# Queries of a gated-expert attention made from gated tokens, summed over experts in PSUM

**Trace summary.** How to read it: one execution, slowest core, us unless ns; L and a number is a source line. 1 busy time by engine, 2 the same in 40 slices (tenths; PEclk the granted TensorE clock), 3 DMA queues, 4 the chain that set the end, 5 groups by cost and what they waited for, 6 DMA issues and landing times.

```text
span 1524.3 us, 24129 instructions
## 1 busy us (share of the span) xinstructions
PE 1390.7 (91%) x8983; PEld 920.4 (60%) x8983; DVE 1178.4 (77%) x2064; ACT 554.6 (36%) x1230; POOL 838.8 (55%) x590
## 2 busy tenths in 40 slices
PE   4578899999999899999999899999999899998987
PEld 1377555774567555774567555774567555774465
DVE  6847777878877977878877977787878877878743
ACT  1221212642155312642165312642155312640164
POOL 0245276565656575566656575655656576543622
PEclk8689999999999999999999999999999999999999
DMA  9620020203020120203020120203020120200000
GB/s 307 189 66 11 24 61 0 57 12 90 1 56 2 44 58 1 56 12 90 1 56 2 45 57 1 57 12 90 0 57 1 39 63 1 57 1 8 0 2 8
DMA packets 35989, 64.45 MB, mean 42 GB/s; under 512 B 4305, under 2 KB 21922, under 8 KB 35234
## 3 DMA queue, kind: packets, MB, share of 16 engines
q1 hardware_dynamic: 31728, 51.13, 12.7%
q10 hardware_dynamic: 2610, 8.63, 1.6%
q0 software_dynamic: 1536, 3.15, 0.7%
HBM read 52.15 MB, written 10.75 MB: 41 GB/s over the span
## 4 chain that ended last, share of the span: by engine, by line
PE 71%; DVE 18%; issue 4%; ACT 4%; POOL 2%; ACTq 1%; DMA 0%; SPq 0%; DVEq 0%; POOLq 0%
PE bank L1239 23%; PE bank L1277 8%; PE bank L1285 8%; PE bank L1300 7%; DVE vb L1480 3%; PE bank L1126 3%; DVE yg L1746 3%; PE bank L1253 3%; PE bank L1074 2%; PE bank L1197 2%; PE bank L1144 2%; PE bank L1188 2%; PE bank L1177 1%; POOL lp L692 1%; DVE nmax L1724 1%
## 5 line engine op out<-in xcount | busy, mean ns | idle before, releaser
L1239 PE MATMUL bank<-wqkv_s,x2T 128*128 128x512 f32 x960 | 452.1, 600 | 9.4 <-DVE yg L1704 5.8
L1239 PEld LDWEIGHTS bank<-wqkv_s,x2T 128*128 128x128 f32 x960 | 170.4, 191 | 175.6 <-issue 139.0
L1704 DVE TENSOR_TENSOR yg<-bank,sg 128x512 f32<-128x512 f32 x336 | 221.3, 682 | 67.6 <-PE bank L1239 36.3
L1724 DVE TENSOR_REDUCE nmax<-bank 128x1 f32<-128x512 f32 x256 | 169.7, 679 | 103.9 <-PE bank L1277 103.9
L957 ACT ACTIVATE pr<-bank,nmax 128x512 f32<-128x512 f32 x256 | 175.9, 687 | 65.9 <-DVE nmax L1724 64.2
L848 ACT ACTIVATE pt<-bank 128x512 f32<-128x512 f32 x256 | 153.0, 598 | 112.2 <-PE bank L1285 110.2
L765 POOL TENSOR_TENSOR vv<-vv,yg 128x512 f32<-128x512 f32 x88 | 111.4, 1266 | 119.4 <-DVE yg L1704 112.4
L1285 PE MATMUL bank<-ident,pr 128*128 128x128 f32 x1024 | 165.8, 285 | 1.5 <-DVE yg L1746 1.5
L1277 PE MATMUL bank<-kT,qT 64*128 64x256 f32 x1024 | 146.1, 404 | 13.6 <-ACT pr L957 11.1
L1285 PEld LDWEIGHTS bank<-ident,pr 128*128 128x128 f32 x1024 | 109.0, 141 | 76.2 <-issue 57.3
L1300 PE MATMUL bank<-pt,vv 128*64 128x128 f32 x2048 | 140.2, 279 | 7.7 <-ACT pt L848 7.7
(11 more groups left out here) (264 smaller groups left out, 2338.0 us busy)
## 6 DMA issues: line engine op xcount, KB each, us to landing
vb<-v_scratch SPq DMA_DIRECT2D x32, 512.0 KB, 5.9
rb<-r_scratch SPq DMA_DIRECT2D x32, 512.0 KB, 7.3
wqkv_s<-in_wqkv_dram ACTq DMA_DIRECT2D x1, 3840.0 KB, 13.3
xr<-in_x_dram SPq DMA_DIRECT2D x8, 256.0 KB, 10.2
v_scratch<-vb SPq DMA_DIRECT2D x8, 256.0 KB, 2.0
r_scratch<-rb SPq DMA_DIRECT2D x8, 256.0 KB, 2.0
xTp<-xT_scratch SPq DMA_DIRECT2D x8, 256.0 KB, 9.9
out_dram<-x SPq DMA_DIRECT2D x8, 256.0 KB, 2.3
```

The source lines that it names most:

```text
L1239: pe.matmul(bk[:, :], x2T[:, t * P:(t + 1) * P], wqkv_s[:, kind, e, :], start=True, stop=True)\
L1704: dve.tensor_tensor(gated(c).rearrange("p (h d) -> p h d", h=H), YB.bank(f"y{c}")[:, :].rearrange("p (h d) -> p h d", h=H), g5[:, t, 1 if ...
L1724: dve.tensor_reduce(nmax[:, a:a + 1], YB.bank(f"s{a}")[:, :], X, ALU.max, negate=True)\
```

**Old kernel.**

- time, median of 3 runs: 1521.68 us (1521.11 to 1526.23)
- the profiled execution: 1526.17 us, span 1524.3 us
- mean granted TensorE clock: 0.975
- TensorE matmul busy: 1390.7 us (91%)
- VectorE busy: 1178.4 us (77%)
- GpSimd busy: 838.8 us (55%)
- ScalarE busy: 554.6 us (36%)
- DMA: 64.45 MB, mean 42 GB/s
- chain that ended last: TensorE 71%, VectorE 18%, ScalarE 4%, issue 4%, GpSimd 2%

**Computes.**

```python
B, T, DIM = (4, 128, 128)
H, E, DH, K = (8, 5, 64, 3)
...
ss_g = ss * ms
sd_g = sd * md
q5 = (x @ Wq).reshape(b, t, H, E, DH)
kv = (x @ Wkv).reshape(b, t, 2, H, E, DH)
k5, v5 = (kv[:, :, 0], kv[:, :, 1])
q = jnp.einsum('bthed,bthe->bhtd', q5, sd_g)
k = jnp.einsum('bthed,bthe->bhtd', k5, ss_g)
v = jnp.einsum('bthed,bthe->bhtd', v5, ss_g)
attn = jax.nn.softmax(jnp.einsum('bhid,bhjd->bhij', q * scale, k), axis=-1)
out = jnp.einsum('bhij,bhjd->bihd', attn, v)
```

**Modification.** Queries are no longer computed token by token and transposed. The tokens' normalised rows are transposed once more into a PSUM bank (`x2`), which stays there for the chunk phase. The query gates are transposed to rows (40 rows of 512 tokens), stored to DRAM, and for each of 20 steps (pair of heads, expert) two of these rows are spread by DMA over all 128 partitions, into one of five slots in buffers that attention uses later. VectorE multiplies the tokens of the bank by both rows (1024 elements), and TensorE multiplies the two products with the two heads' weights, 64 columns each, into the lower and upper half of one bank, where the five experts are summed. Key and value chunks come first and query steps are put between them in eight blocks of two or three; the banks that rotate for the chunks are three instead of four. The plan of the first layer's stages is shifted accordingly (its lines are left out here).

```diff
...
-TAKES = (2, 4)
-TURNED = tuple(e for e in range(E) if e + 1 not in TAKES)
...
-G_LAG, Q_LAG, S_LAG, K_LAG = 1, 3, 2, 5
+NSTEP = HP * E
+G_LAG, S_LAG, K_LAG, GT_AT = 1, 2, 5, 3
+NSLOT = 5
...
+KV_ORDER = ((KEY, 0), (KEY, 1), (VALUE, 0), (KEY, 2), (VALUE, 1), (KEY, 3), (VALUE, 2), (VALUE, 3))
+Q_BLOCKS = ((12, 3), (15, 2), (18, 3), (21, 2), (25, 3), (28, 2), (32, 3), (35, 2))
+def chunks():
+    kv = [(t, kind, e) for kind, t in KV_ORDER for e in range(E)]
+    out, made, j = [], {}, 0
+    for k, c in enumerate(kv):
+        for n in [n for at, n in Q_BLOCKS if at == k]:
+            for i in range(n):
+                made.setdefault(len(out) - n, []).append(j)
+                out.append((j // E, QUERY, j % E))
+                j += 1
+        out.append(c)
+    assert j == NSTEP
+    return out, made
+CHUNKS, MADE_AT = chunks()
 def chunk_kind(c):
-    return c // (KINDS * E), (KEY, QUERY, VALUE)[c // E % KINDS], c % E
+    return CHUNKS[c]
+def ring_place(c):
+    n = sum(1 for k in range(c) if CHUNKS[k][1] != QUERY)
+    return n + 1 if n >= GT_AT else n
+def step_of(c):
+    return CHUNKS[c][0] * E + CHUNKS[c][2]
+LAST_ON_O = max(c for c in range(NCHUNK) if CHUNKS[c][1] != QUERY and ring_place(c) % 3 == 2)
...
             if s[0] == "chunk" and k < NCHUNK:
-                y_units.append((f"y{k}", "dve", k % 4))
-            if s[0] == "chunk" and 0 <= k - Q_LAG < NCHUNK and chunk_kind(k - Q_LAG)[1:] == (QUERY, E - 1):
-                t_units.append((f"q{chunk_kind(k - Q_LAG)[0]}", "act", 0))
+                if k == GT_AT:
+                    y_units.append(("gt", "act", GT_AT % 3))
+                if chunk_kind(k)[1] != QUERY:
+                    y_units.append((f"y{k}", "dve", ring_place(k) % 3))
+                if chunk_kind(k)[1:] == (QUERY, E - 1):
+                    t_units.append((f"q{chunk_kind(k)[0]}", "act", 0))
             if s[0] == "chunk" and 0 <= k - K_LAG < NCHUNK and chunk_kind(k - K_LAG)[1:] == (KEY, E - 1):
                 t_units.append((f"k{chunk_kind(k - K_LAG)[0]}", "act", 1))
             if s[0] == "att" and k < NATT and k % 2 == 0:
-                y_units += [(f"s{a}", "act", (0, 1, 3)[a % 3]) for a in (k, k + 1)]
+                y_units += [(f"s{a}", "act", (3, 0, 1)[a % 3]) for a in (k, k + 1)]
...
+        def step_done(j):
+            c, e = divmod(j, E)
+            return TB.filled(f"q{c}") if e == E - 1 else (tr_part, at(tr_part) + c * (E - 1) + e + 1)
+        def slot_of(j):
+            k = j % NSLOT
+            if k == NSLOT - 1:
+                return pr[:, 0:2, :].rearrange("p a b -> p (a b)")
+            return pt[:, 2 * k:2 * k + 2, :, :].rearrange("p a b c -> p (a b c)") if k < 2 else yg[:, (k - 2) * 2 * T:(k - 1) * 2 * T]
         def adds_before(c):
@@ -492,13 +536,12 @@
         def gated(c):
             t, kind, e = chunk_kind(c)
-            if kind == QUERY:
-                s = q_before(c) % 3
-                return yg[:, s * CW:(s + 1) * CW]
             if e == 0:
                 return k_or_v_sum(t, kind)
             s = adds_before(c) % 3
-            return pr[:, 2, :] if s == 2 else yg[:, (3 + s) * CW:(4 + s) * CW]
+            return yg[:, 2048:2048 + CW] if s == 0 else pr[:, 1 + s, :]
+        gT = xn2[0:H * E, :, :].rearrange("p a b -> p (a b)")
...
+            def gates_in(j):
+                c, e = divmod(j, E)
+                two = gt_d[now[0]].rearrange("(c j e) t -> c e j t", j=2, e=E)[c, e]
+                sp.dma_start(slot_of(j).rearrange("p (j t) -> p j t", j=2), two.unsqueeze(0).broadcast_to((P, 2, T)))\
+                  .then_inc(gx_in[j % NSLOT], 16)
+            def l1_chunk(n):
+                if n == GT_AT:
+                    sp.wait_ge(*YB.was_read("gt"))
+                    sp.dma_start(gt_d[now[0]], gT).then_inc(gt_sent, 16)
+                    sp.wait_ge(gt_sent, at(gt_sent) + 16)
+                    for j in range(NSLOT):
+                        if now[0] > 0 and j == 0:
+                            sp.wait_ge(pv_done, at(pv_done))
+                        if now[0] > 0 and j == 2:
+                            sp.wait_ge(*TB.filled(f"z{NT - 1}", 1))
+                        if j == NSLOT - 1:
+                            sp.wait_ge(st_ready, at(st_ready) + 1)
+                        gates_in(j)
+                if n < NCHUNK and chunk_kind(n)[1] == QUERY and step_of(n) + NSLOT < NSTEP:
+                    sp.wait_ge(*step_done(step_of(n)))
+                    gates_in(step_of(n) + NSLOT)
...
+                bk = open_(YB, "x2")
+                for t in range(NT):
+                    mm = pe.transpose(bk[:, t * P:(t + 1) * P], xn2[:, t, :], ident[:, :])
+                mm.then_inc(y_fill, 1)
...
-                if n < NCHUNK:
+                if n == GT_AT:
+                    bk = open_(YB, "gt")
+                    pe.wait_ge(gates_ready, at(gates_ready) + 2)
+                    g4 = sg[:, :].rearrange("p (t k n) -> p t k n", t=NT, k=2)
+                    for t in range(NT):
+                        mm = pe.transpose(bk[0:H * E, t * P:(t + 1) * P], g4[:, t, 1, :], ident[:, :])
+                    mm.then_inc(y_fill, 1)
+                if n < NCHUNK and chunk_kind(n)[1] != QUERY:
                     t, kind, e = chunk_kind(n)
                     bk = open_(YB, f"y{n}")
                     if n == 2 and now[0] > 0:
                         pe.wait_ge(o_read, at(o_read))
                     pe.matmul(bk[:, :], x2T[:, t * P:(t + 1) * P], wqkv_s[:, kind, e, :], start=True, stop=True)\
                       .then_inc(y_fill, 1)
-                c = n - Q_LAG
-                if 0 <= c < NCHUNK and chunk_kind(c)[1] == QUERY and chunk_kind(c)[2] in TURNED:
-                    t, _, e = chunk_kind(c)
-                    u = f"q{t}"
-                    bk = open_(TB, u) if e == TURNED[0] else TB.bank(u)
-                    if e in TAKES:
-                        pe.wait_ge(q_add, at(q_add) + takes_before(c + 1))
+                if n < NCHUNK and chunk_kind(n)[1] == QUERY:
+                    c, _, e = chunk_kind(n)
+                    j = step_of(n)
+                    bk = open_(TB, f"q{c}") if e == 0 else TB.bank(f"q{c}")
+                    if j + 1 < NSTEP:
+                        pe.wait_ge(qx_mul, at(qx_mul) + j + 1)
                     else:
-                        pe.wait_ge(y_dve, YB.was_read(f"y{c}")[1])
-                    src = gated(c)
-                    for p_ in range(HP):
-                        mm = pe.matmul(bk[:, p_ * P:(p_ + 1) * P], src[:, p_ * P:(p_ + 1) * P], ident[:, :],
-                                       is_transpose=True, start=(e == TURNED[0] and p_ == 0), stop=(e == E - 1),
-                                       skip_group_check=True)
+                        pe.wait_ge(*YB.was_read("x2"))
+                    for hp in range(2):
+                        h = 2 * c + hp
+                        mm = pe.matmul(bk[hp * DH:(hp + 1) * DH, :], wqkv_s[:, QUERY, e, h * DH:(h + 1) * DH],
+                                       slot_of(j)[:, hp * T:(hp + 1) * T], start=(e == 0), stop=(e == E - 1))
                     mm.then_inc(t_fill if e == E - 1 else tr_part, 1)
...
+                for j in MADE_AT.get(n, ()):
+                    if j == 0:
+                        dve.wait_ge(*YB.filled("x2"))
+                    dve.wait_ge(gx_in[j % NSLOT], at(gx_in[j % NSLOT]) + 16 * (j // NSLOT + 1))
+                    xg2 = slot_of(j).rearrange("p (j t) -> p j t", j=2)
+                    dve.tensor_tensor(xg2, YB.bank("x2")[:, :].unsqueeze(1).broadcast_to((P, 2, T)), xg2, ALU.mult)\
+                       .then_inc(qx_mul if j + 1 < NSTEP else x2_read, 1)
                 c = n - G_LAG
-                if not 0 <= c < NCHUNK:
+                if not 0 <= c < NCHUNK or chunk_kind(c)[1] == QUERY:
                     return
                 t, kind, e = chunk_kind(c)
                 if c == 0:
                     dve.wait_ge(gates_ready, at(gates_ready) + 2)
-                if kind == QUERY:
-                    old = [k for k in range(c) if chunk_kind(k)[1] == QUERY]
-                    if len(old) >= 3:
-                        ot, _, oe = chunk_kind(old[-3])
-                        if oe == E - 1:
-                            dve.wait_ge(*TB.filled(f"q{ot}"))
-                        elif oe in TURNED:
-                            dve.wait_ge(tr_part, at(tr_part) + sum(1 for k in old[:-2] if chunk_kind(k)[2] in TURNED[:-1]))
-                        else:
-                            dve.wait_ge(q_add, at(q_add) + takes_before(old[-3]) + 1 + (oe in TAKES))
-                elif e == 0:
+                if e == 0:
                     if kind == KEY and t >= 2:
                         dve.wait_ge(*TB.filled(f"k{t - 2}"))
                 elif adds_before(c) >= 3:
@@ -1703,14 +1780,8 @@
                 dve.wait_ge(*YB.filled(f"y{c}"))
                 dve.tensor_tensor(gated(c).rearrange("p (h d) -> p h d", h=H),
```

(53 more changed lines are left out.)

**Outcome.** Faster: a run takes 1.0% less time than it did.

The changed kernel takes 1507.66 us (median of 6 runs, 1502.39 to 1513.19) against 1522.51 us before: a ratio of 0.9895, 95% interval 0.9868 to 0.9921, so 15 to 16 us faster where 18 us slower was forecast. The profiled execution has a span of 1500.6 us and lies at the fast end of its runs.

What follows compares the result with a forecast made beforehand. The prediction took TensorE to bound the chunk phase, which comes eight times. 8 x (0.3 us more work + about 2 us of waits) gave some 18 us more than 1522.51 us: 1540 us, range 1495 to 1595.

Steps and rivals of the forecast that it cites:

- What bounds the place: Chunk phase: TensorE sets the pace, busy 23.01 of 25 us at its start, VectorE 18.54 and GpSimd 18.71.
- The pair's cost: Query steps on TensorE: a pair of half-width matmuls over 512 columns takes 1.09 us, replacing a 0.86 us query matmul.
- The sum for TensorE: TensorE's query work per batch: 22.4 us before, 22.7 us after, new transposes included, so nothing won.
- New waits of about 2 us per sequence: Chunk phase: 2 to 4 us of new waits expected per batch, entered in the sum as about 2.
- Key and value chunks that come without queries between them: First 12 chunks: GpSimd's adds take 13 us against 10.3 us of TensorE, with rings three deep, so new waits.
- Late loads: Query steps: each fetches 512 KB, 5.9 us to land, five slots ahead; a late one stalls VectorE and TensorE together.
- VectorE's multiply: Query steps on VectorE: multiplying 1024 elements instead of 512 takes near 1.2 us, while 8 adds are lost.
- The other side: Chunk phase: pairs overlap nearly fully at 0.86 us, loads land in time, 4.3 us a batch won, 1487 us; faster 0.28.

**Why the prediction was wrong.**

The prediction was 1540 us, slower; the changed kernel takes 1507.66 us, 1.05% faster (ratio 0.9895, 0.9868 to 0.9921).

**Main cause.** TensorE sets the pace, and the change gave it both less work and fewer waits. From a sequence's first chunk to that of the next, with the granted clock at 1.00, it was 171.4 us before and 167.8 us after; TensorE's busy time in it fell from 162.90 to 161.29 us, and the rest, its waits, from 8.5 to 6.5 us. Over all such sequences the length was 171.1 to 171.4 us before and 167.8 to 168.6 after, and the waits fell by 1.4 us in the mean. The forecast was 0.3 us more work and about 2 us more waits per sequence. The work is shorter because a pair of half-width matmuls side by side takes 0.91 to 0.94 us, little more than one query chunk (0.86 us), and replaces the chunk and the turnings. The waits are fewer under the shifted plan of the first layer's stages. Three runs show this. With the pair kept from running side by side, a step took 1.75 us and the kernel 1626.4 us, 120 us more. With 2.6 us of transposes per sequence taken out of the kernel before and nothing else, it took 1511.16 us (ratio 0.9910, 0.9882 to 0.9939). With the old plan put back on GpSimd, TensorE and VectorE, the new query path took 1534.33 us: TensorE's waits were 10.5 us in a sequence, and nothing was gained.

**What bounds the place: right.** It was said that TensorE sets the pace of the chunk phase, and the run with the pair kept apart confirms it: 16.4 us more work per sequence made the sequence 15 to 16 us longer.

**The pair's cost, put at 1.09 us: wrong, the first of two terms that failed.** It was scaled by four columns to one from attention's half-width product, 16 records of 128 columns in 1.09 us. Two errors lie in that. 1.09 us was the length of the group, with the tail that overlaps the next matmul; from its start, 802.77 us, to the next start it was 1.03 us, 0.064 us a record:

```profile
803.80 0.66 PE L1285 MATMUL bank<-ident,pr 128*128 128x128 f32 x4
```

And only the part that goes with the columns may be multiplied. A full-width record of 512 columns takes 0.43 us (0.86 us for two), so half of it, for two at a time, is 0.215; eight such records took 1.77 us from start to next start, 0.221 each. The excess over half is 0.006 us a record, and 0.010 us for 128 columns (0.064 against half of 0.108): it does not grow with the columns. So an estimate from the rows of the kernel before, 4 x (0.215 + 0.010), gives 0.90 us a pair. The sum for TensorE, which was said to come out even (22.4 against 22.7 us), comes out at 22.4 against 19.4 by these parts. In the busy time of a whole sequence only 1.6 of these 3.0 us are left: over all 20 pairs the mean is 0.94 us, and other matmuls of the phase, moved by the plan, take a little longer; why they do is not shown.

The Trainium skill, TensorEngine Tiling (Array Packing), Key Properties, says that different tiles can load weights and multiply in parallel, and its table of theoretical speedup allows up to 2 times. The trace agrees: 1.75 us a step with both heads in one half of the bank, 0.91 to 0.94 us in two halves, 1.9 times.

**New waits of about 2 us per sequence: wrong, the second and larger term.** They were forecast as added; instead TensorE's waits fell, from 8.2 to 8.9 us per sequence before to 6.5 to 7.7 us after, 1.4 us in the mean. Key and value chunks that come without queries between them were expected to make TensorE wait for GpSimd's sums. In the first 25 us of the phase GpSimd is busy 19.73 us where it was 15.71, but TensorE's idle time before chunk matmuls fell from 9.4 to 3.5 us in the whole execution. Late loads were expected to stall VectorE and TensorE: VectorE idled 3.1 us for them in all. With 15 of the 20 loads of a sequence left out, a sequence was 167.5 us long in the median against 168.3, so these loads cost about 0.8 us; the times (1496.54 us against 1506.21 in the same session) have intervals that overlap. The 85 MB more of transfer run beside the compute. Some new waits did come, elsewhere: of a pair for VectorE's multiply (5.9 us in the whole execution) and of the gates' transposes for their bank (6.7 us). Older ones that the prediction did not weigh went: before the attention scores TensorE idled 11.1 us for ScalarE's softmax exponentials and now 3.2 us.

**What the prediction didn't weigh: the plan of the first layer's stages.** With the old plan on GpSimd, TensorE and VectorE under the new query path the kernel takes 1534.33 us (ratio 1.0056), slower than before and close to the forecast: TensorE's waits are then 2 us per sequence above the kernel before, the size that was forecast, but mostly in another place: before the attention scores they grew from 11.1 to 19.6 us in the whole execution, before the chunks from 9.4 to 11.8. The new plan on four engines without the new query path takes 1582.23 us (ratio 1.0371), with more waits and a granted clock of 0.97 in its sequences. So neither part gains by itself in the forms that were run: the plan decides whether the shorter TensorE work is given back in waits. Neither the whole new plan under the old query path nor the whole old plan under the new one can run, since the engines would wait for each other for ever; so what the plan is worth by itself stays open, and so does which of its stages matters.

**VectorE's multiply, put near 1.2 us: right**, 1.21 us. Twenty of these in place of twenty multiplies of 0.68 us and eight additions of 1.03 us (in the mean) are 2.3 us more per sequence. That VectorE is busy 137.4 us in a sequence where it was 138.9 comes mostly from elsewhere: the first layer's eight scans take 11.7 us in place of 14.9; why was not examined.

**The other side was named** (pairs overlap nearly fully, loads land in time, 1487 us), and both conditions came nearly true. Its 4.3 us per sequence are 3.0 by the parts, because a pair takes 0.91 to 0.94 us and not 0.86, and a sequence became 2.5 to 3.6 us shorter, but with fewer waits in it. Eight times 3.0 us would be 24 us; the medians differ by 15. Part of the difference goes with the clock. Sequences in which the granted clock drops for a while are up to 2 us longer; this happened in one of six middle sequences of the kernel before, and in two and three of six in two profiles of the changed one. Among executions with the same mean granted clock, 0.971, the span was 1526.1 and 1526.9 us before and 1503.2, 1504.1 and 1507.6 us after, 19 to 24 us apart. No run held the clock fixed, so this is an association and not a proof.

**What to carry to other kernels.**

Take a matmul's cost from its start to the next start, at the same number of columns; when scaling it, split what goes with the columns from what is fixed per record, because the difference here (0.91 to 0.94 against 1.09 us, 160 times) was 24 to 29 us, more than the whole change gained. Here two half-width matmuls into the two halves of a bank cost nearly what one full-width matmul does (0.91 to 0.94 against 0.86 us), so the transposition could be had in the matmul itself. And count waits apart from work when one engine's share changes in a statically planned kernel: with the old plan on three engines all of the gain went into new waits, and with the new plan about half of it came from waits that went.

**What the runs showed of the hardware.**

- Two matmuls of 64 output columns, into the lower and upper half of one bank, took 0.91 to 0.94 us for 512 columns of float32, the same pair into one half 1.75 us.
- 128 partitions were filled from two rows of 2 KB in DRAM, 512 KB a load, in 5.1 to 6.4 us from issue to landing (medians of three groups), 20 times per sequence, and 15 of the 20 cost about 0.8 of the sequence's 168 us.
- TensorE's granted clock fell from the level of 2.4 GHz to that of 1.2 GHz (1.00 to 0.50) in a stretch of the chunk phase in which its records show it busy for 9.97 of 10 us, with no load running. Just before, TensorE had run about 2 us of matmuls of one and nine columns. Seven of 18 middle sequences in three profiles showed such a drop, each 1.3 to 2.1 us behind these small matmuls; the same matmuls passed without a drop in the other eleven, and in all six middle sequences of the kernel whose pairs were kept from overlapping. What decides between the two was not found.
